# Key rotation in two products on GpSimd, longer runs for input and output, another table of turns

## The edit

Four things in one. (1) GpSimd's product of the scaled keys with the rotation table, one instruction of 1024 columns, becomes two of 512 columns. (2) The input x is laid out on the host so that each partition's four tokens' rows are one run of 2 KB in DRAM, where there were four runs of 512 bytes; (3) the output likewise, in runs of 1 KB per store. (4) The turns of all five engines and the PSUM banks are another table.

```diff
-                        g_.tensor_tensor(kab[b], kh[b].unsqueeze(1).broadcast_to([P, 2, LH, DH]),
-                                         ROT[:, l, 2:4, t, :].unsqueeze(2).broadcast_to([P, 2, LH, DH]), ALU.mult).then_inc(s_nk[b], 1)
+                        for w in range(2):
+                            last = g_.tensor_tensor(kab[b][:, w, :, :], kh[b][:, :, :], ROT[:, l, 2 + w, t, :].unsqueeze(1).broadcast_to([P, LH, DH]),
+                                                    ALU.mult)
+                        last.then_inc(s_nk[b], 1)
...
-            sp.dma_start(X[0][:, :, :], rows(x[0])).then_inc(s_x[0], 16)
+            sp.dma_start(X[0][:, :, :], x[0]).then_inc(s_x[0], 16)
...
-            sp.dma_start(X[1][:, :, :], rows(x[1])).then_inc(s_x[1], 16)
+            sp.dma_start(X[1][:, :, :], x[1]).then_inc(s_x[1], 16)
...
-                    sp.dma_start(rows(out[b])[:, 2 * part:2 * part + 2, :], X[b][:, 2 * part:2 * part + 2, :]).then_inc(s_out[b], 16)
+                    sp.dma_start(out[b, :, 2 * part:2 * part + 2, :], X[b][:, 2 * part:2 * part + 2, :]).then_inc(s_out[b], 16)
...
 SP_TURNS = (
-    "66766706100116081001128321320620130321323021213030661362323232326623466554455445565444545465")
+    "66787010011061001132666201338202023231123606620130311323322632326623645644554554446556454545")
 PE_TURNS = (
-    "04242100154313156443027021352228942866329647072178301a89222b2cabad722461674ab2492a382bdc06b09a1ca8d3"
+    "02424010211353453561102307422242698439867123710674290ba228bcd62a9a21726844b2a227a84bc0dab362c0ab8916"
...
 POOL_TURNS = (
-    "c011c0cc021c43025134c215c30451c02c34105302c1234542534657abaaaabbb8ba8994ba57ababbab68897b96bbabba9aa"
-    "a988b7abaabaabb868996b7bbaaaabba6889ba9babaaba7b8899a6baaabab7b8b8769a9aabababbb8989")
+    "c0011012c130cc42534520c3105cc4210c43c115320c23454253465a7abaaabbb8b89a94ba5a6abba7bb8897b96abbbb9aaa"
+    "a98a8aaaa67b8bbbb899ba67abababa6b889a9baababba7b8896a9aabaa78bb8bba69a9abaabbb8b7998")
```

More of the change, by code:

```diff
@@ L162 @@
 SP_TURNS = (
-    "66766706100116081001128321320620130321323021213030661362323232326623466554455445565444545465")
+    "66787010011061001132666201338202023231123606620130311323322632326623645644554554446556454545")
 PE_TURNS = (
-    "04242100154313156443027021352228942866329647072178301a89222b2cabad722461674ab2492a382bdc06b09a1ca8d3"
-    "b6b6249d3c27daa4d7d7289b43ba4b6dcdcc76986abccaa77c2dbab4cab53dbc425dcdcc3dd8809196d0c976435881657247"
-    "690a7368b9267b79ab8ab167ad98cd6687c916077bac66db7eeefafef7ffeefbaefb45a32cdc0d84250c3dee9ffeeffe8f8e"
@@ L168 @@
-    "f6e9f749526381415769672b7318a608769867a9bba71609a897b6776dcdba7bc7a66dbaffbffcdeeaffdeeececfdefcffee"
+    "02424010211353453561102307422242698439867123710674290ba228bcd62a9a21726844b2a227a84bc0dab362c0ab8916"
+    "3db24639a2d7da3dcd774ba89b44b62dc8cc79ab66dccaa77c5bdabb3ac4d4b2c25dcdc8cdd3810996d0c794538568167247"
+    "690a72b813a7679b698ba69ab7dc86d6c81769077ab66dca7bf7fefefefeeefabefa4532bcdc0d8402c35edeeefef9fffe88"
+    "f6e9f742695473815761269b731a809a8067686b79a7b9166b97a8776dcdbacb6776abdafffbffcdeaeedeecfecedfcfffee"
@@ L169 @@
     "eeeefffefefef")
 PE_BANKS = (
[L171 to L175, removed]
-DVE_TURNS = (
[L177 to L181, removed]
+    "0102345671023624560564327054723724036407267016462056406426032450265467504526045720407462064016206423"
@@ new lines @@
+    "6743263042606032674520640423026746014206232346401306142612454263567042701745174230734246701451716236"
+    "4160630452014670154604301601302451036134024236745267501601675260476320176450623453605462746172617657"
+    "2416263124503467257650362670470147023405742462301672045620104614523672640762301627456273270134507650"
+    "4235423106420")
+DVE_TURNS = (
+    "00000000011ww1w111113x88293x29x54xx37x446x52x534588x9x5x59abab2b5b44a4ccxa546455d2a4da7462cb4cbd4d73"
+    "a8a8cc45b65db3d5x57439592a4ac5fcf11bb4435a151451d17abd6128b8ee404090405050569dcdc0ac7ac6bbaddbac7cbm"
+    "ddnopmqonreeff0101p01010s1018t80q1t99rsnmpvnou8r8maa99qbbsovutpqbaab889th9rgus0110v10018108109a9abbu"
+    "10vkllkklaaibjbmnpogh0011s0101010m01q1rkolntklkpl88sqij99rmtuonpmqvn88bbo9r9aastpuqvs88raa9b9btuv998"
+    "h8g1bb1a0a101v11ub100b00aijal0hklk11g1k101010l00010jjiklkklliijijij")
@@ L182 @@
 ACT_TURNS = (
[L183 to L186, removed]
+    "ii2qjj424011033678545610a7084222a412b9bc79c16741d098a4d06822bfea2c21c6d9b48842d6420f99782ee0a89c71a2"
@@ L187 @@
+    "4c978ff968hhbbeddj49j74469gg89aiia8cc8be8bdd99elffekklefkmfmknlngghhlijjimm2nn1300aaklbl2blkcnndm13k"
+    "0amakbbe1mmldfc23nnefaabb2jijic130adabbpopdfopcoeklelkfiimjj0nmnk0kolopolpp2mmnn3aakkbbllkm1m2dlnc1k"
+    "n3aal1mbm0b2nne0cfd3aabbf312decbbaajjidcfieppfpoeoojjiipopoop")
 POOL_TURNS = (
-    "c011c0cc021c43025134c215c30451c02c34105302c1234542534657abaaaabbb8ba8994ba57ababbab68897b96bbabba9aa"
-    "a988b7abaabaabb868996b7bbaaaabba6889ba9babaaba7b8899a6baaabab7b8b8769a9aabababbb8989")
+    "c0011012c130cc42534520c3105cc4210c43c115320c23454253465a7abaaabbb8b89a94ba5a6abba7bb8897b96abbbb9aaa"
@@ L437, in _ @@
         def _(sp):
-            rows = lambda t: t.rearrange("(t p) d -> p t d", p=P)
             sp.dma_start(cT[:, :], c).then_inc(s_c, 16)
-            sp.dma_start(X[0][:, :, :], rows(x[0])).then_inc(s_x[0], 16)
+            sp.dma_start(X[0][:, :, :], x[0]).then_inc(s_x[0], 16)
             for dst, src in load_mod:
@@ L1747 @@
         mine = slice(B * core, B * (core + 1))
-        own = {"x": np.ascontiguousarray(a["attn_x"][mine]), "c": np.ascontiguousarray(a["c"][mine].T)}
+        own = {"x": np.ascontiguousarray(a["attn_x"][mine].reshape(B, NT, P, D).transpose(0, 2, 1, 3)), "c": np.ascontiguousarray(a["c"][mine].T)}
         in_maps.append({"in_" + k: v for k, v in {**own, **weights}.items()})
@@ L1752 @@
     args = {k[3:]: nc.dram_tensor(k, v.shape, F32, kind="ExternalInput").ap() for k, v in in_maps[0].items()}
-    out = nc.dram_tensor("out", (B, T, D), F32, kind="ExternalOutput").ap()
+    out = nc.dram_tensor("out", (B, P, NT, D), F32, kind="ExternalOutput").ap()
     adaln_block(nc, **args, out=out)
     r = run_bass_kernel_spmd(nc, in_maps, core_ids=list(range(CORES)))
-    return np.concatenate([core["out"] for core in r.results], 0)
+    return np.concatenate([core["out"].transpose(0, 2, 1, 3).reshape(B, T, D) for core in r.results], 0)
```

## The computation

```python
def l2norm(t):
    return t / jnp.clip(jnp.linalg.norm(t, axis=-1, keepdims=True), 1e-12)
def rotary_xpos(q, k):
    ...
    q = q * cos * scale + rotate_half(q) * sin * scale
    k = k * cos / scale + rotate_half(k) * sin / scale
    return (q, k)
def _layer(x, wqkv, qs, ksc, wo, lg, lb, w1, b1, w2, b2):
    h = shift_token(x)
    q, k, v = jnp.split(h @ wqkv, 3, axis=-1)
    q = l2norm(q) * qs
    k = l2norm(k) * ksc
    q, k = rotary_xpos(q, k)
    o = local_attention(q, k, v)
    x = x + o @ wo
    h = layernorm(shift_token(x)) * lg + lb
    a, g = jnp.split(h @ w1 + b1, 2, axis=-1)
    x = x + (a * gelu(g)) @ w2 + b2
h = _layernorm(x) * (1 + ca) + sa
x = x + ga * _L0_attn_ref(h, Wq, Wk, Wv, Wout, betas)
h = _layernorm(x) * (1 + cb) + sb
x = x + gb * _L0_ffn_ref(h, ...)
```

## Where the time went without the edit

| | |
|---|---|
| time, median of 3 runs | 331.69 us (331.04 to 351.48) |
| the profiled execution's own time | 333.76 us |
| its span, on the slowest core | 331.9 us (cores: 324.0 to 331.9) |
| busy: TensorE matmul, VectorE, ScalarE, GpSimd | 307.6, 254.4, 207.5, 164.7 us |
| chain that ended last, by engine | PE 56%, DVE 13%, DMA 11%, issue 6%, SPq 6%, POOL 5%, ACT 2% |
| granted TensorE clock, slowest core | 0.988 |

### Its profile

How to read it: one execution, slowest core, us unless ns; L and a number is a source line. 1 busy time by engine, 2 the same in 40 slices (tenths; PEclk the granted TensorE clock), 3 DMA queues, 4 the chain that set the end, 5 groups by cost and what they waited for, 6 DMA issues and landing times.

```text
span 331.9 us, 11787 instructions; the slowest of 8 cores (324.0 to 331.9 us)
## 1 busy us (share of the span) xinstructions
PE 307.6 (93%) x4920; PEld 237.2 (71%) x4920; DVE 254.4 (77%) x547; ACT 207.5 (63%) x466; POOL 164.7 (50%) x207
## 2 busy tenths in 40 slices
PE   7799999999898877799879999999999989999994
PEld 5667887787698766469545888886576557889773
DVE  2613768747868896877999979938999999678785
ACT  2156878557675264344568959965486868985640
POOL 1001341495894654778967976002498996600000
PEclk9999999999999997989999999999999999999999
DMA  6945777865756322200242110100100203010002
GB/s 143 262 130 172 198 175 185 173 127 91 191 115 130 88 66 51 67 4 2 41 120 52 47 34 4 34 2 0 34 1 2 64 10 91 2 34 2 1 2 63
DMA packets 31828, 24.98 MB, mean 75 GB/s; under 512 B 21536, under 2 KB 25248, under 8 KB 31648
## 3 DMA queue, kind: packets, MB, share of 16 engines
q1 hardware_dynamic: 31776, 24.24, 30.5%
HBM read 15.72 MB, written 4.78 MB: 62 GB/s over the span
## 4 chain that ended last, share of the span: by engine, by line
PE 56%; DVE 13%; DMA 11%; issue 6%; SPq 6%; POOL 5%; ACT 2%; DVEq 0%; POOLq 0%; ACTq 0%
PE banks L601 9%; PE banks L883 6%; PE banks L860 4%; PE banks L727 4%; PE banks L799 4%; PE banks L717 3%; SPq L484 3%; DMA gz_d<-GZ 3%; PE banks L755 3%; PE banks L632 3%; DMA keep<-in_beta_cols 2%; PE banks L807 2%; PE banks L586 2%; PE banks L890 2%; DMA rowmem<-v_d 2%
## 5 line engine op out<-in xcount | busy, mean ns | idle before, releaser
L1338 ACT ACTIVATE rowmem<-banks 128x512 f32<-128x512 f32 x160 | 89.6, 602 | 55.9 <-PE banks L601 20.8
L1338 ACT ACTIVATE rowmem<-banks,nb,rs 128x128 f32<-128x128 f32 x128 | 46.7, 483 | 7.3 <-DVE nb L1097 7.2
L601 PE MATMUL banks<-WQKV,rowmem 128*128 128x512 f32 x96 | 48.7, 615 | 2.2 <-DVE rowmem L1248 0.9
L1648 POOL TENSOR_TENSOR rowmem<-rowmem,ROT 128x1024 f32<-128x1024 f32 x16 | 37.8, 2364 | 4.7 <-DVE rowmem L1248 4.5
L1338 ACT ACTIVATE rowmem<-rowmem 128x512 f32<-128x512 f32 x44 | 26.3, 628 | 12.0 <-DVE rowmem L1083 7.3
L540 POOL TENSOR_TENSOR rowmem<-early 128x512 f32<-128x512 f32 x16 | 20.4, 1277 | 25.7 <-DVE early L1228 25.7
L1593 POOL TENSOR_TENSOR rowmem<-rowmem,KEEP 128x512 f32<-128x512 f32 x16 | 20.2, 1269 | 23.6 <-PE banks L770 12.1
L1604 POOL TENSOR_TENSOR rowmem<-rowmem 128x512 f32<-128x512 f32 x14 | 22.3, 1594 | 13.1 <-PE banks L783 8.0
L1612 POOL TENSOR_TENSOR rowmem<-rowmem 128x512 f32<-128x512 f32 x14 | 19.0, 1362 | 15.7 <-DVE rowmem L1149 11.8
L632 PE MATMUL banks<-rowmem,early 128*64 128x128 f32 x384 | 25.0, 277 | 0.2
L601 PEld LDWEIGHTS banks<-WQKV,rowmem 128*128 128x128 f32 x96 | 15.5, 189 | 12.6 <-issue 6.0
(11 more groups left out here) (135 smaller groups left out, 678.5 us busy)
## 6 DMA issues: line engine op xcount, KB each, us to landing
v_d<-rowmem SPq DMA_DIRECT2D x8, 512.0 KB, 4.3
rowmem<-v_d SPq DMA_DIRECT2D x32, 128.0 KB, 4.2
rowmem<-rowmem SPq DMA_DIRECT2D x28, 130.0 KB, 2.4
rowmem<-gz_d SPq DMA_DIRECT2D x28, 128.0 KB, 4.0
WQKV<-in_wqkv SPq DMA_DIRECT2D x2, 768.0 KB, 7.9
early<-in_wout SPq DMA_DIRECT2D x2, 512.0 KB, 6.2
W<-in_w SPq DMA_DIRECT2D x1, 682.0 KB
X<-in_x SPq DMA_DIRECT2D x2, 256.0 KB, 6.3
```

The costliest lines, as they stand in the source:

```text
L601: done(mm(dst[:, :], RS[b][:, t * P:(t + 1) * P], WQKV[:, l, w * INNER:(w + 1) * INNER], start=True, stop=True), k, b)
L1338: return nc.scalar.activation(o, i, func, **kw)
L1648: g_.tensor_tensor(kab[b], kh[b].unsqueeze(1).broadcast_to([P, 2, LH, DH]), ROT[:, l, 2:4, t, :].unsqueeze(2).broadcast_to([P, 2, LH, DH]) ...
```

## Measured

Slower: a run takes 3.8% more time than it did.

The changed kernel took 344.11 us, median of 4 runs (343.69 to 344.40). The kernel before took 331.69, 351.48, 331.04 and 347.19 us in the same job. The ratio on record is 1.038 (1.036 to 1.041): slower. It can't be understood without one thing: it sets four executions of the changed kernel, in each of which four of the eight cores ran at a reduced TensorE clock, against the two of the kernel before that by their times, 331.0 and 331.7 us, had none (their clocks are not on record); over all four of each the medians are 344.1 and 339.4 us.

What follows compares the result with a forecast made beforehand. The prediction took TensorE to bound the kernel from about 40 us on, with a chain over transfers ahead of that. Its sum was 331.7 + 0.3 (split) - 0.6 (longer runs) - 1.5 (turns) = 329.9 us, range 325.5 to 334.5.

Steps and rivals of the forecast that it cites:

- starting point: Whole kernel: the forecast started from 331.7 us, the time of the kernel before, and added the terms to it.
- TensorE as the bound from 40 us on: From about 40 us: TensorE bounds the kernel, busy 71.4 and 73.2 of 75 us in two stretches holding most layers.
- The split of GpSimd's product: Key product on GpSimd: 0.17 us more each, 16 times, 2.8 us more work; 0.2 to 0.5 us lost at the end.
- The longer runs of x and the output: Loads and last store: 0.5 us less in the 8.1 us wait for the small load, 0.1 to 0.2 us in the store.
- The turns: All engines: about 2 us gained from TensorE holes and an earlier values store, about 0.5 us lost elsewhere; 1.5 us net.
- The hole in the layers: TensorE's holes of 3.6 and 1.8 us in the two layer stretches; the new turns were to close a third of them.
- The strongest way to the other side: Fixed order on five in-order engines: one late tile holds all behind it, 2 to 3 us in each layer, giving 336 us.

## Looking back

### Why the prediction was wrong

The main cause of the measured outcome is TensorE's granted clock, not the work of the kernel. In all four executions of the changed kernel that the ratio of 1.038 rests on, four of the eight cores were granted 0.81 of the full clock, which lies between the 1.2 GHz level and the 2.4 GHz level, for some 160 us: on one of them from 16.7 to 177.0 us of the span. They ended at 338 to 343 us, while the other four, with the same program, ended at 320 to 327 us. The time is that of the slowest core. The kernel before does the same in most of its executions (21 of 31 in all, two of them told by their time alone) and then takes as long, median 344.5 us on the chip of the experiments, where the changed kernel takes 343.8. The ratio sets it against the two executions of the kernel before that by their times had none, 331.0 and 331.7 us.

What the change adds to this is how often. With the new turns for the first 40 us, 27 of 28 executions had reduced cores; with the old ones 37 of 57. Putting only the old opening (45 us) back gave 2 of 7 at full clock, and keeping only the new one (40 us) gave 0 of 8. So the reduced clock comes more often with the opening of the new table; all counts together would come by chance in about 1 case of 1,000, the last two alone in 1 of 5. Why it does so stays open: which of its products or gaps matters was not tried, and TensorE's busy time in the first 20 us does not explain it: 16.9 us with the new turns alone (no execution of 8 at full clock), 17.1 us with the change but for its turns (5 of 12). The counts show a tendency, not a rule for one execution: 1 of 28 with the new opening did run at full clock, at 328.5 us.

The Trainium skill, in "TensorE: Matmul & The Clock Gate", section "Seeing it yourself", describes a peak-current limiter that takes a die to 13/16 of the clock once three of its cores run dense matmuls, and holds it while the load lasts. The level agrees, 0.81. The extent and, in all but one execution (370.2 us), the end don't: here the cores fell by pairs, 0 and 1, 2 and 3, 4 and 5, 6 and 7, one to three pairs at a time, and in the profiled execution of the changed kernel the full clock came back at 177 us, with the layers still ahead and TensorE busy 74.7 of 75 us in one of their stretches. The measurement decides.

Point by point:

- The prediction gave 329.9 us, 325.5 to 334.5: 331.7 us less 1.8 us for the changes. The step that failed is its starting point: it took 331.7 us, a time at the full clock (0.99 on average on the page of before), as given for both kernels. One of the three times of before, 351.5 us, said that the clock was not given. The fall costs a core of the changed kernel 340.0 - 323.3 = 16.7 us, more than all the terms. That its one execution at full clock throughout, 328.5 us, lies in the range is partly luck, as the points below on the split and the turns show.
- TensorE as the bound from 40 us on: right for the layers, and the reason why a lower clock of TensorE reaches the end. It does so in part only: if all the work in 160 us stretched by the clock, it would cost 30 us (an estimate, 160 x 0.19), and it cost 16.7. From 60 to 150 us a product of 128 rows and 512 columns took 739 ns on a reduced core and 607 on one at full clock, but one of 128 columns 309 and 277.
- At equal clock the forecast had the right direction and some 60 per cent of the size: 1.8 us less were predicted, 2.9 were measured (cores at full clock 326.2 us before, 323.3 after).
- The split of GpSimd's product was to cost 0.2 to 0.5 us. Its price per pair was right: two products of 1271 ns are 2.54 us, in place of 2.36. Its effect on the end had the wrong sign: the kernel with it was about 1.7 us faster at equal clock. It shifted GpSimd's instructions against VectorE's, so that a small VectorE instruction for the softmax no longer started just behind a GpSimd one; its median fell from 606 to 168 ns, and TensorE's hole of 1.8 us between 225 and 300 us closed. On one core of eight the unsplit kernel came into that order too, and there the layers took 2 us less with no split, 127.0 us against 129.0 from the first of these instructions to the last.
- The longer runs of x and the output were to give 0.6 us and gave about 1.5, with an uncertainty of some 0.6. The load behind them lands about 0.8 us earlier, and TensorE's first product for the values starts 0.7 to 1.3 us earlier; the rest is not settled.
- The turns were to give 1.5 us. On top of the other two parts they gave nothing at equal clock (323.0 us without them, 323.3 with them), alone about 1.3 us (324.9 against 326.2). The hole in the layers that they were to close was closed by the split already: with the turns alone TensorE is busy 74.7 of the 75 us from 225 on, and the small instruction's median is 167 ns.
- The strongest way to the other side was said to be a late tile in a fixed order, at 336 us. No such wait was found; the other side came by the clock.

### What to carry to other kernels

A spread of 20 us in three runs can be a second operating point, as here, and a prediction then has to say how often each kernel visits it; look at the clock and span of every core before reading any engine row, and compare cores at equal clock. Here another order of the first 40 us went with a reduced clock in 27 of 28 executions in place of 37 of 57, and it takes counts of executions, not one profile, to see that. An instruction of 8 elements on VectorE waited out a whole GpSimd instruction here, so the worth of splitting or moving GpSimd work can lie in which of the two starts first, and not in its own duration.

### What the runs showed of the hardware

- The reduced clock strikes cores in pairs: of the 81 executions of seven kernels with a clock for each core, 62 had one to three pairs of neighbours at 0.87 to 0.91 on average (0.81 in the one of 370.2 us), and the other cores above 0.95.
- In the profiled executions it set in at one of two places of the span, 15.7 to 16.8 us or 38.7 to 41.1 us, and was over 159 to 161 us later, with 0.81 granted throughout but for single short stretches at 0.5.
- A VectorE instruction with two inputs in SBUF and 8 elements took 1.24 us behind a GpSimd sum of 512 columns that had started 0.05 us earlier, against 0.13 us when it was first. The Trainium skill, in "SBUF — State Buffer", section "SBUF: two separate sides", has the two engines share a pair of ports as an exclusive lock for the whole instruction, where VectorE has two inputs in SBUF and GpSimd reads SBUF as well; by that rule the trace agrees, as the instruction ended 0.02 us after GpSimd's.
